# Routing of a mixture of experts in pieces beside attention's heads, and a bound on the indirect stores of the answers

### Which function is being tuned?

```python
h = layernorm(x) * (1 + ca) + sa
k, q, v = (einsum('ihd,bpd->biph', W, h) for W in (W_K, W_Q, W_V))      # h: 8 x 512 x 128, W: 16 x 64 x 128
attn = softmax(where(causal, q @ k^T, -1e10) / 8)
x = x + ga * (W_O @ concat_heads(attn @ v))                             # ga, gb: floored at 0.25 in size
h = layernorm(x) * (1 + cb) + sb                                        # 4096 tokens
score = relu(h @ rw1 + rb1) @ rw2 + rb2                                 # 128 -> 512 -> 8
mask = top_2(score); gate = softmax(where(mask, score, -inf))
for e in range(8):
    out += gate[:, e:e+1] * (relu(h @ W1[e] + b1[e]) @ W2[e] + b2[e])   # 128 -> 512 -> 128
x = x + gb * out
```

### What was edited?

`PIECES` names ten pieces of the routing's TensorE work, each tied to a head of the sequence loop and to a lag: during sequence b, sequence b-1 goes through residual, layernorm, hidden layer and scores (lag 1), and sequence b-2 through choice, placing and scatter (lag 2). All pieces use the first bank of `ps_proj`. The other engines do their part in `side`, called in each head. The loop goes over sequences of 16 heads; sequences 0, 1, 2 and 7 stand outside it. After the last head `drain` runs what is left, with the splitting of W2 between; W1 of six experts is loaded and split during attention. The routing's buffers hold one sequence. In the expert stage the wait for the last tile's stores is gone; the empty records' answer rows lie at and above the bound of 8192 rows, and the indirect DMA leaves such rows out.

```diff
+PIECES = {0: ("score_cols", 2), 1: ("rows", 2), 3: ("acc", 1), 5: ("place", 2), 8: ("ln", 1), 11: ("hidden0", 1), 12: ("hidden1", 1),
+          13: ("hidden2", 1), 14: ("hidden3", 1), 15: ("scores", 1)}
...
-        def loop(engine, turn):
-
-            turn(0, first=True)
-            with engine.Fori(1, TURNS - 1) as i:
-                turn(i)
-            turn(TURNS - 1, last=True)
...
+        side_bank = proj(0)
...
+        def sequences(engine, sequence):
+
+            sequence(0, (), first=True)
+            sequence(1, (1,))
+            sequence(2, (1, 2))
+            with engine.Fori(3, B - 1) as b:
+                sequence(b, (1, 2))
+            sequence(B - 1, (1, 2), last=True)
+
+        def drain(side, spots=(0,)):
+            for b, stages in ((B, (1, 2)), (B + 1, (2,))):
+                for j in range(HEADS):
+                    for spot in spots:
+                        side(j, b, stages, spot)
+
+        def at_piece(j, b, stages):
+
+            if j in PIECES and PIECES[j][1] in stages:
+                name, lag = PIECES[j]
+                return name, b - lag
...
+            SCATTERS = {(10, 0): 0, (10, 1): 1, (11, 0): 2, (11, 1): 3, (12, 0): 4, (12, 1): 5, (13, 0): 6, (14, 0): 7}
...
+            def rectify(r, f):
+                act.wait_ge(made[f"hidden{f}"], r + 1)
+                wait(act, made["scores"], r)
+                nc.scalar.activation(part_of["relu"][:, f, :], side_bank, ACT.Relu,
+                                     bias=keep["rb1"][:, f:f + 1]).then_inc(read[f"hidden{f}"], 1)
+
...
+            def side(j, b, stages, spot=0):
+                if 2 in stages:
+                    r = b - 2
+                    if j == 0:
+                        copy_scores(r)
+                        find_best(r, 0)
+                    if j == 1:
+                        first_of_equals(r, 0)
+                    if j == 2:
+                        find_best(r, 1)
+                    if j == 3:
+                        first_of_equals(r, 1)
+                        take(r)
+                    if j == 4:
+                        count(r)
+                    if j == 5:
+                        read_place(r)
+                    if j == 8:
+                        find_slots(r)
+                    if j == 9:
+                        weigh(r)
+                if 1 in stages:
+                    r = b - 1
+                    if j == 3:
+                        add_rows(r)
+                    if j == 4:
+                        measure(r)
+                    if j in (6, 7):
+                        centre_rows(r, j - 6)
+                    if j == 10:
+                        h_lo(r)
+                    if j == 15:
+                        bias_scores(r)
...
+                            mask_tile(2)
+                            mask_tile(3)
+                            side(j, b, stages)
+                            if not skip:
+                                for half in range(2):
+                                    make_pt_lo(n - 1, half, (s, u) == (0, 1))
...
+            def piece_of(name, r):
+
+                if name == "acc":
+                    pe.wait_ge(gated, r + 1)
+                    for t in range(NT):
+                        last = nc.tensor.transpose(side_bank[:, t * P:(t + 1) * P], part_of["gated"][:, t * P:(t + 1) * P], ident[:])
+                elif name == "ln":
+                    pe.wait_ge(rows_ready, r + 1)
+                    for t in range(NT):
+                        last = nc.tensor.transpose(side_bank[:, t * P:(t + 1) * P], part_of["ln_rows"][:, t, :], ident[:])
+                elif name.startswith("hidden"):
+                    at = slice(int(name[6:]) * P, (int(name[6:]) + 1) * P)
+                    pe.wait_ge(h_lo_done, r + 1)
+                    last = product(nc, side_bank, keep["rw1"][:, 0, at], keep["rw1"][:, 1, at], h_cols(r, 0), h_cols(r, 1))
+                elif name == "scores":
+                    for f in range(FT):
+                        pe.wait_ge(read[f"hidden{f}"], r + 1)
+                        last = nc.tensor.matmul(side_bank[0:E, :], keep["rw2"][:, f, :], part_of["relu"][:, f, :], start=(f == 0),
+                                                stop=(f == FT - 1))
+                elif name == "score_cols":
+                    wait_apart(pe, read["scores"], r + 1)
+                    for t in range(NT):
+                        last = nc.tensor.transpose(side_bank[:, t * E:(t + 1) * E], score_rows[:, t * P:(t + 1) * P], ident[0:E, 0:E])
+                elif name == "rows":
+                    for t in range(NT):
+                        last = nc.tensor.transpose(side_bank[:, t * P:(t + 1) * P], part_of["h_cols"][:, t * P:(t + 1) * P], ident[:])
+                elif name == "place":
+                    pe.wait_ge(counted, r + 1)
+                    out = side_bank[:, 0:NT * E].rearrange("p (e t) -> p e t", e=E)
+                    nc.tensor.matmul(out, keep["ones"][:], part_of["running"][:, :, 0:NT], start=True, stop=False)
+                    last = nc.tensor.matmul(out, part_of["below"][:], part_of["taken"][:, :, 1:NT + 1], start=False, stop=True)
+                last.then_inc(made[name], 1)
+
+
...
+                            if at_piece(j, b, stages):
+                                pair = i * 2 + s
+                                if u == 0 or (ends and s == 1):
+                                    pe.wait_ge(v_lo_done, pair * 2 + 1)
                                 else:
-                                    make_v(1 - s, i + s, i * 2 + (s + 1), k)
+                                    pe.wait_ge(k_lo_done, pair + 2)
+                                side(j, b, stages)
+
+                            early = (s, u) == (0, 1)
+                            if early:
+                                turn_probs(1 - u, n - 1)
+                            make_scores(s, u, n, 2, i)
+                            make_scores(s, u, n, 3, i)
+                            if not early and not (first and j == 0):
+                                turn_probs(1 - u, n - 1)
+                            if not (ends and s == 1):
+                                if at_piece(j, b, stages):
+                                    name, r = at_piece(j, b, stages)
+                                    pe.wait_ge(read[name], r + 1)
...
+            sequences(pe, sequence)
             attend(1, 0, 4 * TURNS - 2, TURNS - 1)
-            ln_turn(nc, pe, keep, ln2, 0, [proj(1)])
             turn_probs(1, 4 * TURNS - 1)
             attend(1, 1, 4 * TURNS - 1, TURNS - 1)
+            drain(side)
...
-            for item in todo[4:]:
-                scatter(*item)
...
-                    if m:
-
-                        pool.wait_ge(answered[(m - 1) % OUT], ((m - 1) // OUT + 1) * HALVES * 16)
                     for j in range(HALVES):
                         pool.wait_ge(t_answer, m * HALVES + j + 1)
                         row = picked_up[m % IN][:, j, AT_ROW:AT_ROW + 1].bitcast(U32)
                         nc.gpsimd.indirect_dma_start(out=dram["answers"], out_offset=bass.IndirectOffsetOnAxis(ap=row, axis=0),
-                                                     in_=answer[m % OUT][:, j, :], in_offset=None).then_inc(answered[m % OUT], 16)
+                                                     in_=answer[m % OUT][:, j, :], in_offset=None,
+
+                                                     bounds_check=CHOICES * TOKENS - 1, oob_is_err=False).then_inc(answered[m % OUT], 16)
```

More of the change, by code:

```diff
@@ L422, in tiles_of @@
     return slice(b * NT, (b + 1) * NT)
[L425 to L438, removed]
@@ L441, in add_acc, with rows_at @@
[L441 to L452, removed]
+def rows_at(x, r, t=None):
+    if t is None:
+        return x[:, bass.ds(r * NT, NT), :]
+    return x[:, bass.ds(r * NT + t, 1), :].rearrange("p a n -> p (a n)")
@@ L566, in _ @@
[L566 to L578, removed]
@@ new lines, in side, with sequence @@
+            def side(j, b, stages, spot=0):
+                if j == 9 and 2 in stages:
+                    load_w1(b - 2)
+            def sequence(b, stages, first=False, last=False):
+                for t in range(SEQ_TURNS):
+                    i = b * SEQ_TURNS + t
+                    fill(b, t)
+                    if first and t == 0:
+                        continue
+                    for s in range(2):
+                        load_weights(i, t, s)
+                        if t == 0 and s == 1:
+                            load_sequence(b)
+                        double_keys(i * 2 + (s - 1), 1 - s)
+                    if t == 2:
+                        side(9, b, stages)
@@ L583, in _ @@
+            sequences(sp, sequence)
             double_keys(2 * TURNS - 1, 1)
@@ L597, in normalise, with add_turn @@
                                             ALU.mult, ALU.mult).then_inc(normed, 1)
[L599 to L612, removed]
+            def add_turn(b, t):
+                i = b * SEQ_TURNS + t
```

(138 more changed lines are left out.)

787 lines of the change are left out of this document (354 added, 433 removed).

### Where does the old version spend its time?

How to read it: one execution, slowest core, us unless ns; L and a number is a source line. 1 busy time by engine, 2 the same in 40 slices (tenths; PEclk the granted TensorE clock), 3 DMA queues, 4 the chain that set the end, 5 groups by cost and what they waited for, 6 DMA issues and landing times. The chain is left out here.

```text
span 1144.6 us, 26379 instructions
## 1 busy us (share of the span) xinstructions
PE 991.9 (87%) x6585; PEld 890.6 (78%) x6585; DVE 909.7 (79%) x2554; ACT 790.0 (69%) x2018; POOL 554.0 (48%) x845
## 2 busy tenths in 40 slices
PE   4499999999999999999999999998977208999960
PEld 4389999999999999999999999997433108988860
DVE  6789898989898989898989898988875306777755
ACT  2488888888888888888888888886744005555530
POOL 4234444444444444444444444444537765777764
PEclk9799999999999999999999999999988659999985
DMA  7244353435353444353444344431412216656626
GB/s 171 83 131 124 114 140 98 122 116 137 101 138 101 135 122 119 101 154 104 119 119 130 109 119 119 126 87 34 124 28 63 70 64 208 213 206 209 208 91 225
DMA packets 102316, 142.58 MB, mean 125 GB/s; under 512 B 17944, under 2 KB 56736, under 8 KB 102272
## 3 DMA queue, kind: packets, MB, share of 16 engines
q1 hardware_dynamic: 94464, 130.59, 39.5%
q0 software_dynamic: 4544, 9.38, 2.4%
q10 hardware_dynamic: 3264, 2.10, 0.7%
HBM read 18.99 MB, written 28.64 MB: 42 GB/s over the span
## 5 line engine op out<-in xcount | busy, mean ns | idle before, releaser
L596 POOL TENSOR_SCALAR probs<-probs,inv_sum 128x512 f32<-128x512 f32 (+3 forms) x512 | 266.2, 533 | 427.3 <-DVE inv_sum L707 427.3
L664 ACT ACTIVATE probs<-probs,neg_max 128x512 f32<-128x512 f32 (+3 forms) x512 | 285.2, 567 | 4.8 <-DVE neg_max L722 3.2
L703 DVE TENSOR_TENSOR pt_lo<-ps_probsT,pt_hi 128x896 fp32r<-128x896 f32 (+1 forms) x256 | 207.9, 823 | 63.1 <-ACT pt_hi L643 59.6
L722 DVE CUSTOM_DVE_ANT_0 probs<-ps_scores,mask 128x512 f32<-128x512 f32 (+3 forms) x512 | 238.3, 484 | 12.0 <-PE ps_scores L796 5.7
L643 ACT ACTIVATE pt_hi<-ps_probsT 128x896 fp32r<-128x896 f32 (+1 forms) x256 | 166.7, 703 | 104.6 <-PE ps_probsT L818 104.5
L89 PE MATMUL ps_out<-pt_hi,v_hi 128*128 128x256 f32 (+2 forms) x512 | 166.6, 325 | 2.3 <-DVE pt_lo L703 2.2
L90 PE MATMUL ps_out<-pt_lo,v_hi 128*128 128x256 f32 (+2 forms) x512 | 165.8, 324 | 0.0
L91 PE MATMUL ps_out<-pt_hi,v_lo 128*128 128x256 f32 (+2 forms) x512 | 165.8, 324 | 0.0
L795 PE MATMUL ps_scores<-k_twice,q_both 128*128 128x256 f32 (+2 forms) x512 | 162.8, 329 | 1.8 <-DMA k_pad<-k_lo 1.2
L818 PE MATMUL ps_probsT<-ident,probs 128*128 128x128 f32 x1280 | 160.8, 272 | 0.5 <-POOL probs L596 0.5
L796 PE MATMUL ps_scores<-k_pad,q_both 128*128 128x256 f32 (+2 forms) x512 | 160.5, 324 | 0.0
(11 more groups left out here) (195 smaller groups left out, 2301.5 us busy)
## 6 DMA issues: line engine op xcount, KB each, us to landing
k_twice<-k_hi SPq DMA_DIRECT2D x256, 128.0 KB, 2.3
w_in<-hT SPq DMA_DIRECT2D x39, 512.0 KB
slots<-empty_records SPq DMA_DIRECT2D x32, 520.0 KB, 3.1
w_in<-aw SPq DMA_DIRECT2D x64, 256.0 KB, 2.3
k_pad<-k_lo SPq DMA_DIRECT2D x128, 128.0 KB, 2.4
tile_in<-slots SPq DMA_DIRECT2D x39, 130.0 KB, 2.3
h_in<-hT SPq DMA_DIRECT2D x8, 512.0 KB, 3.0
w_raw<-in_L_ffn_W SPq DMA_DIRECT2D x16, 256.0 KB, 2.9
```

Of the source, the lines that this page charges most:

```text
L596: nc.gpsimd.tensor_scalar(probs[u][:, at], probs[u][:, at], inv_sum[:, u, k:k + 1], 1.0, ALU.mult, ALU.mult).then_inc(normed, 1)
L664: nc.scalar.activation(probs[u][:, s_cols(qt)], probs[u][:, s_cols(qt)], ACT.Exp, bias=neg_max[:, u, k:k + 1], scale=-1.0, accum_out=row_s ...
L703: nc.vector.tensor_tensor(pt_lo[:, a:b], ps_pt[:, a:b], f32(pt_hi[:, a:b]), ALU.subtract).then_inc(pt_lo_done, 1)
L722: nc.vector.tensor_tensor_reduce(probs[u][:, s_cols(qt)], ps_s[k % 2][:, 0:WIDTH[qt]], mask[:, S - WIDTH[qt]:S], -SM_SCALE, HUGE, ALU.add, ...
```

### How fast was the old version?

| | |
|---|---|
| time, median of 3 runs | 1150.03 us (1146.18 to 1151.31) |
| the profiled execution's own time | 1146.4 us |
| its span | 1144.6 us |
| mean granted clock of TensorE | 0.944 of full speed |
| busy: TensorE / VectorE / ScalarE / GpSimd | 991.9 / 909.7 / 790.0 / 554.0 us |
| bytes moved by DMA | 142.58 MB |

### What was predicted before the run?

The prediction took attention to be bound by TensorE where the change acts. Its terms summed as 1150 - 92 + 80 + 2 - 10 = 1130 us, with a range of 1085 to 1170.

### Did it help?

The kernel now needs 2.5% more time.

The changed kernel takes 1177.20 us (median of 4 runs, 1174.67 to 1179.37) against 1148.11 us before (median of 4 runs, 1146.03 to 1151.31): a ratio of 1.025, 95% interval 1.0211 to 1.0289. It is slower by 2.5%.

A forecast was written before the change was run, and what follows sets the result against it.

The forecast's parts named there:

- a way to a slower time: In attention: the one bank's round trips and VectorE's chains stall TensorE 1.2 us a head, adding 125 us; slower: 0.22.
- 80 us inside attention: Inside attention: the price of the routing moved there, at least 62 us raised to 80 us.
- at least 62 us: Inside attention: some 9.6 us of routing work on TensorE per sequence, over six and a half sequences.
- 18 us on top: Inside attention: the addition for the shared projection bank and VectorE work ahead of the probabilities' low parts.
- 4.1, 2.9 and about 3 us: TensorE's routing work per sequence: 8 score matmuls, 12 hidden matmuls, then transposes and placing, given as some 9.6 us.
- VectorE's 10.5 us: Inside attention: VectorE's routing work per sequence, centring alone over 2 us, set against 9.8 us of slack.
- 92 us off the stage behind attention: Between attention and the first expert tile: of some 150 us, about 92 us go.
- The drain itself: Behind attention: routing of the last two sequences, gate to choice and 8 scatters, estimated at 50 us.
- The start of the experts: Behind the drain: the entry into the experts, put at 8 us.
- 10 us from the experts' stage: Expert stage: the bound on the stores gives 10 us at most likely; GpSimd idled 27.2 us for earlier answers.
- 3.7 us of work per tile against 3.84 us: Expert stage: casts and issue still take about 3.7 us per tile, against 3.84 us in smooth stretches.
- Preparation: Before attention: preparation gains 2 us of constants.

### Why was the prediction wrong?

The forecast was 1130 us with a range of 1085 to 1170; the kernel takes 1177.2 us, and the direction was wrong too: it was forecast faster and is slower. The prediction's account of what goes and where the price is paid was right; the size of that price was not. It also named a way to a slower time, stalls of 1.2 us a head on the one bank and VectorE's chains that end near 1175 us. That time was met, but partly by luck: the stalls do not stand in nearly every head, and the largest single part of the price, 55 of 116 us, is TensorE's work.

**The main cause.** Attention had no room on TensorE: in the kernel before it is busy for 726.3 of 728 us there. The routing put inside it lengthened attention by 116.4 us (728.4 to 844.8), and took only 79.4 us off what lies behind it. The 117 us of the two windows over attention are accounted for like this:

| | us | from |
|---|---|---|
| the routing's own matmuls | 55 | from each start to the next start in the timeline, idle time left out: 8.6 us for a whole sequence; a run with 44 of them cut got 40.0 back |
| lower granted clock | 13.5 | one minus the granted clock over windows of 4 us sums to 15.2 us after, 1.7 before |
| TensorE idle | 32.8 | 34.5 us after, 1.7 before |
| attention's own matmuls further apart, at full clock and with TensorE counted as busy | about 15 | what is left |

**The step that failed: 80 us inside attention.** The prediction took at least 62 us for the routing's work on TensorE and 18 us on top for the shared bank and the order on VectorE. The work came to 55 us and what stands on top to 61. (Its terms for the work, 4.1, 2.9 and about 3 us, add up to 10.0 and not 9.6, which decides nothing.) Four things make up the 61 us, and they overlap.

First, the readers' order. A head is counted from 0 to 15 in its sequence. In head 3 the residual is read out of the shared bank behind the choice's chain, and TensorE's next projection waits for it, up to 1.84 us a sequence and 11.7 us in all; the head takes 9.09 us in place of 5.74. With the routing's readers of the bank sent to another tile, attention lost 17.0 us. With the choice of the two best experts left out it lost 16.2 us, and this wait fell to 7.0 us. The two gains overlap.

Second, the clock. In the profiled execution TensorE's granted clock fell to the lower level seven times behind the first head: four times behind the wait of head 3 and three times behind the loop's way back. In sequence 4, matmuls of 256 columns start 0.21 us apart after the wait in place of 0.12. Sequence 3 has a wait of the same length and no fall. The windows behind both (busy us of TensorE, weight loads, VectorE, ScalarE and GpSimd, then granted clock, DMA share, GB/s):

```profile
387.00:391.00 4.00, 4.00 (x30) 3.77 (x29) 3.12 (x13) 3.06 (x11) 1.29 (x3) 1.00 0.18 68
497.00:501.00 4.00, 4.00 (x20) 3.81 (x20) 1.66 (x3) 1.95 (x6) 0.00 (x0) 0.58 0.09 35
```

Heads 3 and 4 together take 14.0 us in sequences 3 and 7, without a fall, and 15.5 to 15.6 us in sequences 2, 4, 5 and 6, with one: a fall costs about 1.5 us. Where the wait was taken away or shortened to 1.1 us, in the two runs just told, it fell behind no head 3. The Trainium skill, "TensorE: Matmul & The Clock Gate", section "HAM oscillation — how this bites in real kernels", describes waits inside a kernel after which the next work starts at the lower clock; the trace agrees in four of the six sequences with a wait of 1.8 us. The prediction had no term for the clock. The 13.5 us are those of the profiled execution, whose mean clock was 0.940; the other three had 0.946 to 0.948 and took 1174.67 to 1179.37 us, against 1178.97.

Third, the loop: it had a body of four heads and now has one of sixteen, and at its way back ScalarE and VectorE stood still for 1.73 and 2.44 us. Written out as straight code, attention lost 11.4 us, part of which is the clock's fall behind these stops. The Trainium skill, "Runtime: NRT & Kernel Launch", section "Instruction fetch mechanics", says that a taken branch whose target has left the fetched pages stalls the engine until it is fetched. The trace agrees as far as it goes: the short body, whose heads take 5.71 to 5.77 us at every place, shows no stop and the long one does. No run here varied the length of the body or shows that the stop is a fetch.

Fourth, heads in which VectorE is full. Heads 6, 7 and 9 have no piece of TensorE's and take 6.60, 6.36 and 6.33 us in place of 5.74, and with most of the routing's matmuls cut they took 6.61, 6.37 and 6.29. VectorE centres rows or weighs in them. Head 7 of sequence 4 before and after, with the centring behind it:

```profile
463.29:469.03 5.74, 5.74 (x43) 5.52 (x43) 5.50 (x17) 5.14 (x14) 2.09 (x4) 1.00 0.77 203
520.04:526.40 6.36, 6.36 (x50) 6.13 (x48) 6.23 (x18) 5.62 (x16) 2.08 (x4) 1.00 0.53 124
524.11 0.91 DVE L950 TENSOR_SCALAR ln_rows<-x_rows,mean,rstd 128x128 f32 x2
```

TensorE counts as busy all through this head although it has no more work than before, as its matmuls only start further apart. Such heads are part of the 15 us that the table leaves over.

**That VectorE's 10.5 us fit nearly into its 9.8 us of slack** was reasoned on totals, and that misled. (An idle share of 30 in 290 us makes 9.5 us in 16 heads, not 9.8.) VectorE got only 53.5 us more work over all of attention, about 8 us a sequence, and ended with more idle time than before (141 us against 78). Still TensorE waited for it, because its work stood ahead of something that TensorE needed, and because the slack of a sequence cannot be moved to one head: head 7 left VectorE 0.24 us, and 0.91 us of centring were put there. Moving the routing's work on VectorE to the other side of the low parts shortened head 3 to 7.19 us and lengthened heads 1, 4, 8 and 9, and attention took 8.2 us more in all.

**92 us off the stage behind attention** was 79.4. The drain itself came as estimated: from the end of TensorE's last attention product at 917.0 us to the last scatter's issue at 966.7 us are 50 us, 139.2 before. The start of the experts was underpriced: the last scatter's issue and the first store of an answer are 28.6 us apart after and 20.3 before. Nearly all of this lies ahead of the first tile's load, which is issued 11.1 us after the last scatter in place of 3.1. The timeline of the changed kernel shows a fresh start between them, with the biases' load and the gate's matmuls behind it, which used to stand beside the routing (the biases' load at 801.3 us):

```profile
966.71 0.96 POOL L726 DMA_INDIRECT slots<-records,slot  x1 [0.31 <-issue]
973.22 0.40 SPq L1377 DMA_DIRECT2D biases<-in_L_ffn_b  x1
...
974.98 3.60 PE L1501 MATMUL ps_turn<-gate_diagonal,ones 128*128 128x512 f32 x4 [20.19 <-DVE gate_diagonal L1457]
```

**10 us from the experts' stage** were 4.6 us, and put alone into the kernel before, the bound gave 4.9 us (1143.25 against 1148.17). The prediction's own figures, 3.7 us of work per tile against 3.84 us, make 0.14 us for each of 39 tiles, 5.5 us; it gave no reason for the rest. The issue does not keep its old price either: with the bound and without the wait one takes 1121 ns in place of 1004.

**Preparation** moved by 0.4 us where 2 were allowed.

What stays open: with TensorE's matmuls at 55 us, 11.4 for the loop and 17.0 for the readers, some 33 of the 116 us were removed by no run. The full heads of VectorE are read from the trace alone, as no run took the centring or the weighing away. How much the layernorm's steps on GpSimd, which stand between normalisations from head 5 on, are worth was not tried either.

### What carries over to other kernels?

Work moved beside a stage comes at full price if the stage's limiting engine has no idle time: here 55 us of matmuls went from a stage where TensorE often waited into one where it hardly ever did. Look at the engine that fills the stage first, and expect more on top for waits, clock and code (here another 61 us). Count the slack of the other engines head by head and not over a sequence. A step that reads a bank which the full engine needs next belongs ahead of every chain in its engine's order, and it pays to check what the same chain holds up at its new place.

### What did the runs show of the hardware?

- One wait of 1.84 us inside a stage that had run at 2.4 GHz was followed by more than 2 us at 1.2 GHz (granted clock 0.58 from 497 to 501 us). A wait of 1.8 us at the same place was followed by no fall in sequences 3 and 7. Over attention such stretches cost 13.5 us more than before, with 34.5 us of idle time in all.
- The router's eight score matmuls took 3.60 us inside attention and 6.46 us in the drain, where the window has a granted clock of 0.50:

```profile
941.74 6.46 PE L1249 MATMUL ps_proj<-relu,rw_sb 128*8 128x512 f32 x8 [0.78 <-ACT relu L825]
...
935.00:945.00 10.00, 7.67 (x13) 2.50 (x12) 0.69 (x1) 3.10 (x5) 6.09 (x6) 0.50 0.14 47
```

- Scatters by indirect DMA between two normalisations cost attention nothing that can be seen: heads 11 to 14 take 6.46, 6.46, 6.42 and 6.65 us in sequence 1, which has none, and 6.47, 6.46, 6.41 and 6.67 us in sequence 2, which has six of its eight in them.
- With a bound on the indirect stores and no wait for the tile before, an issue takes 1121 ns against 1004 in the mean of 78. Which of the two makes it longer is not shown. The bound saves the wait that kept stores to shared rows apart, and together they gave 4.9 us (1143.25 us against 1148.17).
